# Keys and values stored apart, loads in another order, one attention tile turned by TensorE, and idle products first, in a gated cross-attention kernel

**Profiler page.** One profiled execution on the slowest core, in us unless ns is written; L12 is line 12 of the kernel. 1 busy time (PEld: TensorE's weight loads), 2 busy tenths in 40 slices (PEclk: granted clock), 3 DMA queues, 4 the chain that ended last, 5 costly groups with the idle time before them and its releaser, 6 DMA issues.

```text
span 1088.1 us, 18287 instructions
## 1 busy us (share of the span) xinstructions
PE 1040.1 (96%) x7207; PEld 586.0 (54%) x7207; DVE 620.0 (57%) x1067; ACT 619.4 (57%) x687; POOL 645.6 (59%) x349
## 2 busy tenths in 40 slices
PE   8969999999999999999999999999999999989875
PEld 3535544444544555555665666666656655655542
DVE  6867949653222455555555645654654654667656
ACT  5756635432122676655666756666756567577733
POOL 4458678433000588756667856657865667678841
PEclk9989999999999999999999999999999999999996
DMA  9777664762323999999999999999999999999983
GB/s 337 249 245 216 200 223 126 165 97 53 76 74 101 207 204 212 214 204 191 202 185 205 196 196 201 182 206 195 188 223 198 177 201 173 164 187 172 182 169 116
DMA packets 521064, 198.93 MB, mean 183 GB/s; under 512 B 486468, under 2 KB 501700, under 8 KB 520980
## 3 DMA queue, kind: packets, MB, share of 16 engines
q1 hardware_dynamic: 520980, 197.77, 88.4%
HBM read 56.88 MB, written 13.63 MB: 65 GB/s over the span
## 4 chain that ended last, share of the span: by engine, by line
PE 83%; DMA 5%; DVE 4%; SPq 3%; POOL 2%; ACT 2%; issue 1%; POOLq 0%; DVEq 0%; ACTq 0%
PE ps L559 30%; PE ps L795 19%; PE ps L769 11%; PE ps L810 10%; PE ps L812 5%; PE ps L696 3%; PE ps L581 2%; POOL region_y L1698 1%; SPq L521 1%; DMA v_scratch<-region_o 1%; SPq L519 1%; DMA ln_t<-stage 1%; DMA region_c<-region_b 1%; DMA region_o<-region_y 1%; DVE p_max L1534 1%
## 5 line engine op out<-in xcount | busy, mean ns | idle before, releaser
L1698 POOL TENSOR_TENSOR region_y<-p,region_b 128x1536 f16<-128x1536 f32 x128 | 396.7, 3100 | 279.8 <-ACT region_b L1237 259.0
L1227 ACT ACTIVATE p<-ps,p_max 128x1536 f32<-128x1536 f32 x128 | 197.2, 1541 | 200.7 <-DVE p_max L1534 200.6
L1534 DVE TENSOR_REDUCE p_max<-ps 128x1 f32<-128x1536 f32 x128 | 224.9, 1757 | 131.4 <-PE ps L795 131.4
L795 PE MATMUL ps<-region_q,region_c 96*128 96x512 f16 x1152 | 269.8, 379 | 0.8 <-DMA region_c<-region_q 0.8
L810 PE MATMUL ps<-region_q,region_c 128*128 128x192 f16 x1536 | 207.6, 246 | 11.0 <-DMA region_o<-region_y 6.8
L1237 ACT ACTIVATE region_b<-ps,p_max 128x1536 f16<-128x1536 f32 x128 | 196.5, 1535 | 31.7 <-DMA region_c<-region_b 31.5
L812 PE MATMUL ps<-region_q,region_o 128*128 128x96 f16 x1536 | 202.3, 206 | 0.0
L810 PEld LDWEIGHTS ps<-region_q,region_c 128*128 128x128 f16 x1536 | 150.2, 98 | 28.3 <-issue 8.2
L795 PEld LDWEIGHTS ps<-region_q,region_c 96*128 96x128 f16 x1152 | 105.3, 98 | 108.8 <-issue 1.1
L812 PEld LDWEIGHTS ps<-region_q,region_o 128*128 128x128 f16 x1536 | 150.2, 98 | 13.6
L559 PE MATMUL ps<-region_w,region_q 128*128 128x512 f16 x576 | 135.4, 381 | 4.2 <-POOL region_w L1698 2.4
(11 more groups left out here) (147 smaller groups left out, 1111.4 us busy)
## 6 DMA issues: line engine op xcount, KB each, us to landing
stage<-ctx_in SPq DMA_DIRECT2D x16, 512.0 KB, 4.8
stage<-ctx_t_in SPq DMA_DIRECT2D x15, 512.0 KB, 6.9
stage<-wq_in SPq DMA_DIRECT2D x16, 384.0 KB, 3.9
stage<-wo_in SPq DMA_DIRECT2D x16, 384.0 KB, 4.3
k_scratch<-region_o SPq DMA_DIRECT2D x12, 384.0 KB, 5.3
region_q<-k_scratch SPq DMA_DIRECT2D x8, 576.0 KB, 5.7
region_q<-v_scratch SPq DMA_DIRECT2D x8, 576.0 KB, 6.6
x_res<-x_in SPq DMA_DIRECT2D x8, 512.0 KB, 9.4
```

Source lines behind the costliest of these rows:

```text
L795: ins = nc.tensor.matmul(bank(NSB * (m % 2) + sb_), q_head[0:HD, b, h, hq, qt * P:(qt + 1) * P], k_head[0:HD, b, hk, sb_ * 512:(sb_ + 1) * ...
L1227: nc.scalar.activation(p32[:, m % 2, :], rows, ACT.Exp, bias=p_max[:, m % 4:m % 4 + 1], accum_out=den[:, m % 4:m % 4 + 1]).then_inc(e32_ok, 1)
L1534: nc.vector.reduce_max(p_max[:, m % 4:m % 4 + 1], rows, axis=AX, negate=True).then_inc(max_ok, 1)
L1698: return nc.gpsimd.tensor_tensor(out, a, b, op)
```

**Starting point.**

| What | Value |
|---|---|
| Median of 3 runs | 1092.38 us (1090.7 to 1094.98) |
| The profiled execution's own time | 1089.94 us |
| Its span in the profile | 1088.1 us |
| TensorE (PE) busy | 1040.1 us, 96% of the span |
| VectorE (DVE), ScalarE (ACT), GpSimd (POOL) busy | 620.0, 619.4, 645.6 us |
| Granted TensorE clock, mean of the span | 0.985 of full speed |
| TensorE busy in the stretch 60 to 90 us | 20.97 of 30 us, granted clock 0.83 |
| TensorE busy in the stretch 1045 to 1060 us | 12.64 of 15 us, granted clock 1.00 |
| TensorE busy in the stretch 1060 to 1075 us | 9.05 of 15 us, granted clock 0.67 |
| TensorE busy in the stretch 1075 to 1088.1 us | 5.90 of 13.1 us, granted clock 0.63 |

**Task.**

```python
x = x + tanh(g_xattn[0]) * fake_quant(layernorm(x)) @ fake_quant(ctx)            # block 1, ctx: 2 x 1024 x 1024
x = x + tanh(g_ffn[0]) * (layernorm(x) @ W_base.T + b_base + 0.5 * fourier(low_rank(layernorm(x))))
                                                                                 # block 2
hidden = concatenate([ctx, layernorm(x)], axis=1)                                # block 3: 1024 + 512 keys
q = layernorm(x) @ Wq.T;  k = hidden @ Wk.T;  v = hidden @ Wv.T                  # 16 heads, 4 of keys, 96 wide
x = x + tanh(g_xattn[1]) * softmax(q @ k.T / sqrt(96)) @ v @ Wo.T
logits = layernorm(x) @ router.T + router_bias                                   # block 4: 64 experts, top 8
w = softmax(logits), kept where among the top 8
x = x + tanh(g_ffn[1]) * (layernorm(x) * w.sum() + w @ expert_bias)
```

**Patch.** Five things are changed. (1) The stores of keys and of values have a semaphore each; ScalarE's copies of the next keys wait for the stored keys alone, its first copy of the next values for the stored values. (2) The sync engine issues the store of the first step's keys right behind the first four context loads, and the store of its values behind the fifth; the loads of x tiles 4 to 7 come after the rest of the context loads and the third turn of x; the later stores and loads are ordered likewise. (3) In the second step ScalarE and VectorE take the first two value tiles ahead of the fourth x tile's scaling and quantisation, and in the third step keys and values ahead of the sixth's. (4) The attention output of token tile 6 for the last head group (index 30) is turned by TensorE, as that of tile 7 (31) already was, and no longer split by GpSimd and turned by a DMA; its output products run between the last weighings, and the order of the end on all engines follows. (5) TensorE starts with 32 products of a matrix of ones, 128x128 by 128x128, whose result is not used; the matrix has its own semaphore.

```diff
@@ -342,14 +342,16 @@
             def load_x(i):
                 sp.dma_start(x_tile(i), x_d[i * P:(i + 1) * P, :]).then_inc(x_ld, 16)
 
-            def store_kv(t, b, s0):
+            def store_keys(t, b, s0):
                 sp.wait_ge(k_lo_ok, NJ * (t + 1))
                 for h in (HI, LO):
                     dst = k_dram[b, h].rearrange("(j p) s -> p j s", p=P)[:, :, s0:s0 + QL]
-                    sp.dma_start(dst, k_out[:, :, h, :]).then_inc(kv_stored, 16)
+                    sp.dma_start(dst, k_out[:, :, h, :]).then_inc(k_stored, 16)
+
+
+            def store_values(t, b, s0):
                 sp.wait_ge(v_lo_ok, 4 * (t + 1))
                 dst = v_dram[b].rearrange("k p s w -> p k s w")[:, :, s0 // P:s0 // P + 4, :]
-                sp.dma_start(dst, v_out[:, :, :, :]).then_inc(kv_stored, 16)
+                sp.dma_start(dst, v_out[:, :, :, :]).then_inc(v_stored, 16)
 
...
@@ -390,34 +392,40 @@
             sp.dma_start(rb[:, :], rb_d).then_inc(rb_ld, 16)
             for n in range(RING):
                 load_ctx(0, n)
+            store_keys(0, 0, 0)
             turn_x(0)
             turn_x(1)
+            load_ctx(0, 4)
+            store_values(0, 0, 0)
+            for n in range(RING + 1, NC):
+                load_ctx(0, n)
+            turn_x(2)
             for n in range(RING, NC):
-                load_ctx(0, n)
                 load_x(n)
-            store_kv(0, 0, 0)
+            load_ctx_t(2, n_done, RING + 1)
+            store_keys(1, 0, QL)
+            turn_x(3)
+            load_ctx_t(3, c_split, 2 * RING + 1)
+            store_values(1, 0, QL)
             sp.wait_ge(low_zero, 2)
             sp.dma_start(enc_f[0:R, :], enc_d).then_inc(enc_ld, 16)
             sp.dma_start(enc_f[R2:RK, :], enc_d).then_inc(enc_ld, 16)
-            turn_x(2)
-            load_ctx_t(2, n_done, RING + 1)
-            turn_x(3)
-            load_ctx_t(3, c_split, 2 * RING + 1)
-            store_kv(1, 0, QL)
             turn_x(4)
             for n in range(RING):
                 load_ctx(1, n)
             turn_x(5)
             for n in range(RING, NC):
                 load_ctx(1, n)
-            store_kv(2, 1, 0)
+            store_keys(2, 1, 0)
+            store_values(2, 1, 0)
             for n in range(RING):
                 load_ft(n, n_done, NC + RING + n + 1)
             turn_x(6)
             turn_x(7)
             for n in range(RING, NC):
                 load_ft(n, f_used, n - RING + 1)
-            store_kv(3, 1, QL)
+            store_keys(3, 1, QL)
...
@@ -542,7 +550,6 @@
                 if m - LAST in STORE:
                     store(STORE[m - LAST])
 
-            turn_o(o_at(NU - 1))
             turn4(5)
             store(2)
...
@@ -644,6 +651,10 @@
                                                start=False, stop=c == NC - 1, skip_group_check=True)
                     ins.then_inc(f_used, 1)
 
+            pe.wait_ge(ones_ok, 1)
+            for n in range(32):
+                nc.tensor.matmul(bank(7, P), ones_h[:, :], ones_h[:, :], start=True, stop=True)
...
@@ -892,42 +903,48 @@
                     weigh(m - LAG)
 
 
-            def turn_last(js):
+            def turn_last(at, k, js):
                 for j in js:
-                    ins = nc.tensor.transpose(bank(4)[:, j * P:(j + 1) * P], o_tok[:, 1, j * P:(j + 1) * P], ident[:, :])
+                    ins = nc.tensor.transpose(bank(at)[:, j * P:(j + 1) * P], o_tok[:, k % 2, j * P:(j + 1) * P],
+                                              ident[:, :])
                 ins.then_inc(lt_ready, 1)
 
-            def out_last(at, half, js):
+            def out_last(at, k, half, js):
                 for j in js:
-                    ins = passes(bank(at), split_passes(lambda h: o_t[:, 1, h, j, :],
+                    ins = passes(bank(at), split_passes(lambda h: o_t[:, k % 2, h, j, :],
                                                         lambda h: wo[:, h, j, half * 512:(half + 1) * 512]),
                                  j == 0, j == NJ - 1)
                 if j == NJ - 1:
                     ins.then_inc(wo_ready, 1)
 
-            weigh(NU - 3)
+            pe.wait_ge(exp_ok, NU - 1)
+            pe.wait_ge(o_ok, NU - 4)
+            turn_last(0, 30, (0, 1, 2))
             pe.wait_ge(fin_ok, 5)
             expert_mix(7, 2, 1)
+            weigh(NU - 3)
+            pe.wait_ge(lt_lo, 1)
+            out_last(1, 30, 0, (0, 1, 2))
+            out_last(2, 30, 1, (0, 1))
             weigh(NU - 2)
+            out_last(2, 30, 1, (2,))
             pe.wait_ge(exp_ok, NU)
             expert_mix(5, 3, 0)
             pe.wait_ge(o_ok, NU - 1)
-            turn_last((0, 1))
+            turn_last(4, 31, (0, 1))
             weigh(NU - 1)
+            pe.wait_ge(lt_lo, 2)
+            out_last(0, 31, 0, (0, 1))
+            pe.wait_ge(o_ok, NU)
+            turn_last(4, 31, (2,))
+            pe.wait_ge(fin_ok, 7)
+            expert_turn(5, 4)
+            out_last(3, 31, 1, (0, 1))
+            pe.wait_ge(lt_lo, 3)
+            out_last(0, 31, 0, (2,))
+            out_last(3, 31, 1, (2,))
             pe.wait_ge(fin_ok, 6)
             expert_mix(7, 3, 1)
-            pe.wait_ge(lt_lo, 1)
-            out_last(2, 0, (0, 1))
-            out_last(3, 1, (0, 1))
-            pe.wait_ge(o_ok, NU)
-            turn_last((2,))
-            out_product(0, 60)
-            out_product(1, 61)
-            pe.wait_ge(lt_lo, 2)
-            out_last(2, 0, (2,))
-            out_last(3, 1, (2,))
-            pe.wait_ge(fin_ok, 7)
-            expert_turn(5, 4)
             pe.wait_ge(wx_ok, 5)
             router(5, 5)
             pe.wait_ge(fin_ok, 8)
@@ -935,7 +952,7 @@
             expert_mix(6, 4, 1)
             expert_turn(4, 5)
             for half in range(2):
-                pe.wait_ge(wo_free, 61 + half)
+                pe.wait_ge(wo_free, 63 - half)
                 pe.wait_ge(y7_ok, half + 1)
                 for c in range(half * NC // 2, (half + 1) * NC // 2):
                     ins = nc.tensor.transpose(bank(half)[:, c % 4 * P:(c % 4 + 1) * P],
@@ -972,13 +989,15 @@
 
             def keys(t):
                 if t > 0:
-                    act.wait_ge(kv_stored, 48 * t)
+                    act.wait_ge(k_stored, 32 * t)
                 for j in range(NJ):
                     act.wait_ge(k_ready, NJ * t + j + 1)
                     copy(k_out[:, j, HI, :], bank(j)).then_inc(k_hi_ok, 1)
 
             def values(t, tt):
                 act.wait_ge(v_ready, 4 * t + tt + 1)
+                if t > 0 and tt == 0:
+                    act.wait_ge(v_stored, 16 * min(t, 4))
                 copy(v_out[:, :, tt, 0:HD], bank(3 + tt % 2, KVD).rearrange("p (k d) -> p k d", k=KV)
                      ).then_inc(v_hi_ok, 1)
 
@@ -1058,11 +1077,11 @@
             for n in range(RING, NC):
                 scale_ctx(0, n)
             keys(1)
-            scale_x(3)
             values(1, 0)
             add_beta(0)
             add_beta(1)
             values(1, 1)
+            scale_x(3)
             split_ctx(2, (0, 1))
             add_beta(2)
             values(1, 2)
@@ -1216,7 +1235,7 @@
             for m in range(NU):
                 t, u = m // UPS, m % UPS
                 last = m - LAST
-                if o_at(m) is not None:
...
@@ -1250,19 +1269,19 @@
                 if last in SCALE_X:
                     expert_scale(SCALE_X[last])
 
-            def take_last(js):
-                act.wait_ge(lt_ready, 1 + js.start // 2)
-                if js.start == 0:
-                    act.wait_ge(wo_ready, 60)
-                copy(o_t[:, 1, HI, js, :], bank(4)[:, js.start * P:js.stop * P].rearrange("p (j q) -> p j q", q=P)
+            def take_last(n, at, k, js):
+                act.wait_ge(lt_ready, n)
+                act.wait_ge(wo_ready, 2 * k - 2)
+                copy(o_t[:, k % 2, HI, js, :], bank(at)[:, js.start * P:js.stop * P].rearrange("p (j q) -> p j q", q=P)
                      ).then_inc(lt_hi, 1)
 
+            take_last(1, 0, 30, slice(0, 3))
             expert_norm(5)
-            take_last(slice(0, 2))
-            take_last(slice(2, 3))
-            expert_norm(6)
+            take_last(2, 4, 31, slice(0, 2))
+            take_last(3, 4, 31, slice(2, 3))
             expert_weights(5, 4)
             expert_scale(4)
+            expert_norm(6)
             expert_exp(5)
             act.wait_ge(ln_ok, LN4 + 8)
...
@@ -1388,12 +1407,12 @@
             for n in range(RING, NC):
                 quant_ctx(0, n)
             keys(1)
-            quant_x(3)
             values(1, 0)
+            values(1, 1)
             dve.wait_ge(x_ld, 2 * 16 * TPB)
             stats(4, LN1)
             stats(5, LN1)
-            values(1, 1)
+            quant_x(3)
             stats(6, LN1)
             stats(7, LN1)
...
@@ -1403,14 +1422,14 @@
             nc.vector.reduce_sum(w_sum[:, :, :].rearrange("p c r -> p (c r)"), coef, axis=AX).then_inc(wsum_step, 1)
             values(1, 3)
```

(44 more changed lines are left out.)

**Estimate beforehand.** TensorE, 96% busy, was taken as the bound, so only its standing still could pay. Gains of 10 (front), 0.5 (start) and 5 us (end) made 15.5: 1092.4 - 15.5 = 1077 us, range 1071 to 1086.

**Effect.** The edit saved 1.4% of the run time.

| | Before | Changed |
|---|---|---|
| Median of 4 runs | 1091.54 us (1090.61 to 1094.98) | 1076.77 us (1072.96 to 1078.63) |
| Ratio, 95% interval | | 0.9855, [0.9819, 0.989] |
| Profiled execution: own time, span | 1089.94, 1088.1 us | 1076.0, 1074.2 us |

The kernel became 14.8 us faster. Timeline of TensorE in the changed kernel, 0 to 260 us, answering to the earlier trace rows. L656 are the products of ones, L588 the first keys, L566 the other products (L559 before), L628 the column sums.

A forecast was written before the change was run, and what follows sets the result against it.

The forecast's parts named there:

- this gap: Second step's values, 54 to 71 us: TensorE's 9.03 us idle and 2 us of slower products go, 11 us gained.
- Two causes behind one gap: Second step: the wait runs through the first values' store (12.43 us), then the fourth x tile's quantisation; the change removes both.
- new short waits on loads: After the front's shift: about 1 us taken off the 11 us gained.
- the other engines' slack: Up to 290 us TensorE has no other gap, so this slack should let the front's shift through.
- The front: Second step's wait and slow products removed, less new waits on loads: 10 us of the 15.5 us gain.
- The end: Tile 6's output products before the last weighing: its statistics start about 5 us earlier, 5 us gained.
- Tile 7's statistics: At the end: they start earlier by the same amount as tile 6's, about 5 us.
- The idle products: At the start, where 72 products take 18.45 us while halves of weights and context arrive: at most 0.5 us returned.
- Slower by a late column sum: Later x loads and split stores delay third step's context or column sums, clock drops, end gains nothing: 1098 us; slower, chance 0.03.

The follow-up runs named there:

- the front alone: The kernel before with only the stores, loads and value halves changed, without the products of ones: 1082.07 us beside 1091.01 (ratio 0.9918).
- the end alone: The kernel before with only tile 6's turn and the new order of the end, without the products of ones: 1084.39 us beside 1091.01 (ratio 0.9944).

**Why the prediction was right.**

**The main cause.** The kernel became 14.8 us faster, and the larger part came from one wait that went away. Keys and values of the context are made in four steps; in the second, TensorE stood still for 9.03 us until a low half of values left PSUM. I counted on this gap being on the path that sets the end, and it was. From the second step's keys to the third step's the kernel before needed 42.31 us and the changed one 31.14 us, with TensorE busy throughout. The difference of 11.17 us is the 9 us of the gap and the 2 us by which the 48 products after it were slower (9.94 us instead of 7.96), at first at 0.50 of the clock; I had counted 11. The Trainium skill ("TensorE: Matmul & The Clock Gate", What's actually happening) describes two rates of the clock gate, a full and a half one; the trace agrees, with 1.00 before the gap, 0.50 from 71 to 75 us, and a mean of 0.99 from 75 to 90. With the front of the change alone the kernel took 1082.07 us beside 1091.01 (ratio 0.9918), so this part makes 8.9 us of the 14.8.

**Two causes behind one gap.** I named the store of the first step's values and the quantisation of the fourth x tile, and both count. With only the quantisation's order put back TensorE waited 5.75 us (1084.88 us in all, one execution), with only the stores put back 3.67 us (1086.03 us, one execution). Neither half would have done: in both, the third step's keys start at 77.3 to 77.5 us, where the kernel before has 80.97 and the changed one 69.39. The store's 12.43 us is the longest piece of the chain of waits; yet once it is out of the way, ScalarE and VectorE still stand before the value half with their own queue. Which of the two weighs more isn't shown: the stretch that both lie in varied by 2.73 us between two executions with the old front.

**What was lost on the way.** I took off 1 us for new short waits on loads, and said that the other engines' slack should let the shift through. It let most of it through: of the 11.58 us at the third step's keys 9.55 us were left at block 1's first product and 7.65 at block 2's, because TensorE waited 1.85 us for GpSimd's column sums and 1.73 us for a turned tile. So the waits came, though not on loads, and the term was too small for that execution. In the profiled executions of two other kernels with the same front (the front alone; the whole change but for tile 6's early products) the column sums cost 0.8 us and the turned tile nothing, and 10.0 us were left at block 2. The front was sized at 10 us and gave 8.9. In the profiled execution of the front alone 2.3 us more had gone between block 2 and tile 6's statistics; what took them stays open, and so does why the two waits differ from one execution to the next. What their slack hangs on was shown in part: with GpSimd's rows started 8.7 us earlier the wait for column sums vanished, but VectorE's quantisation slowed from 0.69 to 2.5 us an operation beside GpSimd, TensorE lost 8.09 us elsewhere, and the kernel took 1088.35 us in the one execution there is.

**The end.** I counted 5 us from doing tile 6's 18 output products before the last weighing, the last products of the attention itself; the end alone gave 6.6 (1084.39 beside 1091.01 us). The mechanism held: with the products behind the last weighing again, and all else as changed, the kernel took 1080.92 us (ratio to the kernel before 0.9896, against 0.9855 for the whole change: 0.0041, or about 4.5 us, though the intervals, [0.9866, 0.9925] and [0.9819, 0.989], overlap), and tile 6's statistics started 9.24 us after the last weighing's start instead of 3.62. Tile 7's statistics, which I had said would follow by the same amount, came 6.21 us sooner after that start. The term was mis-sized because I took only tile 6's products and additions off the chain (3.90 us and, from the start of the last addition to the statistics, 0.89 us). Two products of the expert mix (0.54 us) and six of tile 7's twelve output products (2.70 us for twelve before, 1.29 us for six now) also left the chain ahead of the statistics, while the turn's copy and low half took 0.55 us more: 3.90 + 0.89 + 0.54 + 1.41 - 0.55 = 6.19 us, as the statistics began 6.20 us sooner.

**The idle products.** I gave them at most 0.5 us, and they gave none that can be seen. With them the second step's keys started at 38.25 us in the changed kernel; without them, in the kernel with the front alone, at 38.16 us, although nothing else before that point differs but the time at which loads land. (These are single executions; no run took the idle products alone out.) With the products of ones TensorE finished its first 18 key products at 9.48 us and then waited 1.50 us for ScalarE's context half, and the remaining 54 took 11.83 us from 10.98 us. That half arrives with the load, warm or not.

**Slower by a late column sum.** I gave 0.03 to a slower kernel, at 1098 us, a figure that I had not worked out from rows. The strongest way to end slower was that TensorE would wait at the third step's context or the column sums instead. The wait for the column sums came, but with 1.85 us in the profiled execution, and the clock did not drop again there (1.00 from 120 to 150 us).

**The sum.** I forecast 10 + 0.5 + 5 = 15.5 us and 14.8 were measured. Measured alone, the front came out 1.1 us short and the end 1.6 us long, and the idle products gave nothing that can be seen: 8.94 + 6.62 = 15.56 us. The 0.8 us between that and the whole lies within the intervals. So the two mechanisms were right, but that the sum came within 1 us is in part luck: the errors of its terms cancelled.

**What to carry to other kernels.**

When a chain of waits shows one long transfer ahead of the busiest engine's gap, look also at what the freed engine does next: here the store and a quantisation stood one behind the other, and taking either away alone left 3.7 to 5.8 us of a 9 us wait. Where one execution of each half is all there is, don't rank the two. A gain at the front reaches the end as far as the other engines' slack goes; list who would be late first, and don't move VectorE's large elementwise work beside GpSimd's to make room. Work that is ready before the last dependent step belongs in that step's waits, even if that needs another way of turning its operand.

**What the runs showed of the hardware that I had not expected.**

VectorE's quantising operations (128x1024, one tensor input, in fp32) take 0.69 us alone and mostly 2.5 to 2.9 us while GpSimd adds tiles of 128x1024. With GpSimd moved beside them the median of eight rose from 694 to 2492 ns, close to the 2390 ns of one GpSimd addition. The profile shows this as busy time of VectorE, not as a wait. The Trainium skill ("SBUF — State Buffer", Who interferes with whom) says that VectorE in its two-port modes, which copies, casts and tensor_scalar operations such as these can enter, and GpSimd exclude each other for a whole instruction. The trace agrees with that: 0.69 us became 2.50 beside additions of 2.39 us. Whether these operations ran in a two-port mode no run here shows.

The store of 768 KB of values landed 12.43 us after its issue when eight loads of context and x and both key stores had just been issued ahead of it (15.56 and 12.9 us in two other executions of that order), and 6.6 us after it in the changed kernel, when that was a single load of context. So of the time that a chain shows as one transfer a good part, here 5.8 of 12.43 us, can go with the order of issue.
